# Cross-attention on 8 cores: value products of two key tiles side by side, a projection quarter between key scores, and query parts sent as they are written

## The chip, the cores and the metric

The kernel runs on all 8 cores of one Trainium2 chip. No core talks to another. Core c takes batch row c // 2 and half c % 2 of that row's 1024 queries, so each core has 512 queries against all 1024 keys. The metric is the device time in microseconds of the slowest core.

## The reference, cut to what matters

The inputs have 4 batch rows of 1024 queries and 1024 keys, model width 1024. There are 8 key/value heads, each with a group of 4 query heads of width 32.

```python
q = hidden_state @ Wq + bq                     # 1024 -> 32 heads of 32
k = encoder_hidden_state @ Wk + bk             # 1024 -> 8 heads of 32
v = encoder_hidden_state @ Wv + bv
scores = einsum('bkgld,bksd->bkgls', q, k) / sqrt(32) + mask
out = einsum('bkgls,bksd->bkgld', softmax(scores), v)
x = out.reshape(b, l, 1024) @ Wo + bo + hidden_state
return (x - mean(x)) * rsqrt(var(x) + 1e-6) * gamma + beta
```

All of it is float32. The mask of these inputs is zero everywhere, and the kernel takes the branch without a mask after it has summed the mask's absolute values.

## The kernel before

**Precision.** A float32 operand is split into a high part in fp32r and a low part that is the rest. Projections are then three products (high by high, high by low, low by high). For the scores the parts are stacked on partitions: `q_stack` holds for each query head the rows q high, q high, q low (32 each) and two rows with the negated row maximum in a high and a low part; `k_stack` holds k high, k low, k high and two rows of ones.

**Stages.** First the key projection, the query projections of heads 0 and 1 and the value projection, with the first row maxima between them. Then a loop over 8 heads x (0 to 7) of 8 steps s, one key tile of 128 keys each (L523 to L557). Last the output projection and the normalisation (L559 on).

**One step on TensorE**, in order: key scores of query heads 0 and 1 (`score_k`, L472), the values of the key tile before (`times_v`, L483), key scores of query heads 2 and 3, then "ahead" work for the next heads. `score_k` writes 128 keys by 512 queries into one half of `sc_k`; there are two halves, so heads 2 and 3 wait for ScalarE's exponentials of heads 0 and 1, and heads 0 and 1 of the next step wait for those of 2 and 3. ScalarE (L684) writes each exponential to `probs[:, s, h]`.

**Values.** `times_v(x, s)` (L475) multiplies the four query heads of one tile by V: four matmuls (8 records in the trace) that stand side by side in the array, 32 columns each, and accumulate in `out_ps`. The last one raises `pv_done`. The values of tile 7 of a head stand in step 0 of the next head, so `pv_done` reaches 8(x+1) there.

**Ahead work.** `ahead(x, s)` names the row tiles of later heads whose row maxima are taken in this step, by `ROWS_AT` 1, 3, 2, 2, 1, 2, 2, 3 in steps 0 to 7. Each is a `score_q` (L418, two matmuls of 512 keys), and VectorE reduces it at L833. There are two buffers `sc_q`, so row r waits for the maximum of row r - 2 (`q_maxed`, L416). `begin_ahead` (L513) does the first of a step's rows and, in steps 6, 7, 0 and 1, one quarter of a later head's query projection (`q_terms`, six matmuls, L377). Then come the other rows of the step.

**Sums of the exponentials.** The softmax denominator needs the sum over all eight key tiles. GpSimd adds tile k to tile k+1 for k = 0 to 4 (L763 to L765), each addition in two pieces of 128x1024. The addition of tiles 0 and 1 waits until the values of both have been taken (`pv_done` of 8x + 2), for it overwrites tile 1. Tiles 6 and 7 are added by VectorE in two pieces (`add_pair`, L874), in step 0 of the next head once `pv_done` is 8(x+1). Then GpSimd adds its chain's end to that pair (L768 to L770), two pieces more, and in step 4 TensorE sums over the partitions (`sum_keys`, L496). For heads 0 to 4 GpSimd so has 12 pieces a head, for head 5 it has 10.

**VectorE's order** in a head: the pair and one row maximum in step 0, three maxima and the low part of q (`q_out`, L787) in step 1, two maxima and a split of Wq (L783) in step 2, maxima in steps 3 and 4, in step 5 the reciprocal of the sums (L849 to L854), the low part of the row maximum (L840) and more maxima.

**Queries to their stack.** ScalarE writes q high (L613, `q_out1`), VectorE q low (L787, `q_out2`). SyncE's queue then issues 12 copies of 64 KB to `q_stack` (L304), waiting for `q_out2` before the first of them. `store_max` (L306) copies the high and the low part of the negated maximum (L310) once both are there.

Of the kernel before, what the change touches and what calls it, by code (L numbers as in the profile page):

```python
# [31 lines left out]
ST = L // P  # L32
# [9 lines left out]
R = R3 + 2  # L42


PAIR_AT, TURN_AT, WIDE_AT = 0, 5, 6
NORM_AT, SCALE_AT, SPLIT_AT = [5] * 7 + [3], [5] * 7 + [4], [5] * 7 + [5]
QUARTERS = 4
# [61 lines left out]
def cross_attention(nc, xT, x_rows, ctxT, mask, maskT, wq, wk, wv, bq, bk, bv, wo, bo, gamma, beta, identity, out):  # L109
# [3 lines left out]
    with ExitStack() as st:  # L113
# [92 lines left out]
        q_out1, q_out2, k_out1, k_out2, v_added = sem("q_out1"), sem("q_out2"), sem("k_out1"), sem("k_out2"), sem("v_added")  # L206
# [6 lines left out]
        max_turned, max_high, max_ready = sem("max_turned"), sem("max_high"), sem("max_ready")  # L213
# [11 lines left out]
        LAST = NX - 1  # L225
# [32 lines left out]
        def _(sp):  # L258
# [36 lines left out]

            def stack_q(m):

                sp.wait_ge(q_out2, m + 1)
                if m == 0:
                    sp.wait_ge(k_projected, 4)  # L300
                wait(sp, k_scored, EXPS * (m - 2))
                for row, part in enumerate((q_out_hi, q_out_hi, q_out_lo)):
                    for h in range(HEADS):
                        sp.dma_start(f32(q_stack[m % 3][row * D:(row + 1) * D, h]), f32(part[h * D:(h + 1) * D])).then_inc(q_loaded[m % 3], 16)  # L304

            def store_max(x):  # L306

                sp.wait_ge(max_ready, x + 1)
                for part in range(2):
                    sp.dma_start(f32(q_stack[x % 3][R3 + part:R3 + part + 1]).rearrange("o h (t l) -> o (h t) l", l=P),  # L310
                                 f32(neg_max_t[max_rows(x), part])).then_inc(nm_loaded[x % 3], 16)

# [50 lines left out]
        def _(pe):  # L363
# [111 lines left out]
            def times_v(x, s):  # L475

                pe.wait_ge(exp_done, EXPS * x + HEADS * (s + 1))
                if s == 0:
                    wait(pe, raw_out, x)
                    if x == 0:  # L480
                        pe.wait_ge(flag_step, 1)
                for h in range(HEADS):
                    last = nc.tensor.matmul(out_ps[h * D:(h + 1) * D], v_sb[:, s, x * D:(x + 1) * D], probs[:, s, h],  # L483
                                            start=s == 0, stop=s == ST - 1, tile_position=(0, h * D))
                last.then_inc(pv_done, 1)
# [15 lines left out]
            def sum_last(s):  # L501

                for tile in LAST_PARTS.get(s, ()):
                    if tile == LAST_PARTS[5][0]:
                        pe.wait_ge(sums_read, LAST)
                    if tile == CHAINS[LAST]:
                        pe.wait_ge(key_added, ADD_PIECES * added(NX))
                    for h in range(HEADS):
                        last = nc.tensor.matmul(misc[h * D:(h + 1) * D], ones[:], probs[:, tile, h], start=tile == LAST_PARTS[5][0],
                                                stop=tile == CHAINS[LAST], tile_position=(0, h * D))  # L510
                    last.then_inc(last_summed, 1)

            def begin_ahead(x, s, rows):  # L513
# [3 lines left out]
                if s in Q_AT:  # L517
                    m = x + Q_FIRST - (s in Q_AT[2:])
                    if m < NX:
                        q_terms(m, Q_AT.index(s))  # L520

            pe.wait_ge(v_added, ST)
            for x in range(NX):  # L523
                for s in range(ST):
                    if s == 0:
                        pe.wait_ge(nm_loaded[x % 3], ring(x, 3, 32))
                    rows = ahead(x, s)
                    score_k(x, s, 0)
                    score_k(x, s, 1)
                    if wide(x, s):  # L530
                        score_k(x, s, 2)
                        score_k(x, s, 3)
                    if s > 0:
                        times_v(x, s - 1)
                        if x == LAST:
                            sum_last(s)
                    elif x > 0:
                        times_v(x - 1, ST - 1)
                    if x > 0 and len(SUMS_AT[x - 1]) == 1 and s == SUMS_AT[x - 1][0]:
                        sum_keys(x - 1, 0)  # L540
                    if s == TURN_AT and x < LAST:
                        turn_max(x + 1)
                    if (x, s) == (0, 0):
                        begin_ahead(x, s, rows)
                    if not wide(x, s):
                        score_k(x, s, 2)
                        score_k(x, s, 3)
                    if (x, s) != (0, 0):
                        begin_ahead(x, s, rows)
                    for ahead_x, r in rows[1:2]:  # L550
                        score_q(ahead_x, r)
                    if x > 0 and len(SUMS_AT[x - 1]) > 1:
                        for n, at_s in enumerate(SUMS_AT[x - 1]):
                            if at_s == s:
                                sum_keys(x - 1, n)
                    for ahead_x, r in rows[2:]:
                        score_q(ahead_x, r)  # L557
# [502 lines left out]
```

## Time and profile before

Three timed runs gave 381.64, 382.26 and 382.26 us. The profiled execution took 382.0 us on the device.

| what | core 2, the slowest |
|---|---|
| profiled execution's own time | 382.0 us |
| span, first to last instruction | 380.2 us (all cores 378.1 to 380.2) |
| PE busy | 357.5 us, 94% |
| DVE busy | 296.4 us, 78% |
| ACT busy | 204.8 us, 54% |
| POOL busy | 224.2 us, 59% |
| mean granted TensorE clock | 0.988 (all cores 0.988 to 0.994; core 1 has 0.994) |

The engines are PE (TensorE), PEld (its weight loads), DVE (VectorE), ACT (ScalarE), POOL (GpSimd) and SP (SyncE). A merged record such as "x8" gives the start of the first instruction and the time to the end of the last. A bracket gives the engine's idle time before the record and what ended it. PE's records overlap, as matmuls are pipelined; the distance from one start to the next is what a matmul costs.

### The profile page before, as it was taken

The page shows a single profiled execution, that of the slowest core. Times are in us where ns is not written, and L with a number is a line of the kernel's source. Part 1 is how long each engine was busy: PE and PEld are TensorE (multiplying, and loading weights), DVE is VectorE, ACT ScalarE, POOL GpSimd, SP SyncE. Part 2 cuts the span into 40 slices and gives each one's busy share as a digit, 9 for nine tenths or more (in the row PEclk, how much of TensorE's full clock was granted, in tenths as well). Part 3 has the DMA queues.
Part 4 walks back from the last instruction along what each step waited for, and adds up shares of the span by engine and source line. Part 5 has one row for each costly group of instructions (what it writes and reads, how often), then busy time and mean ns, then how long its engine had stood idle before and what let it go on. Part 6 is the DMA issues. An engine that isn't in the chain of part 4 may idle for free.

```text
span 380.2 us, 5142 instructions; the slowest of 8 cores (378.1 to 380.2 us)
## 1 busy us (share of the span) xinstructions
PE 357.5 (94%) x1826; PEld 219.0 (58%) x1826; DVE 296.4 (78%) x432; ACT 204.8 (54%) x364; POOL 224.2 (59%) x93
## 2 busy tenths in 40 slices
PE   1999999979989999999999999999899999999992
PEld 1878899855456546546544653664344333478881
DVE  2496569985958997997999799797796549994974
ACT  3575583315756666666666666466575787530000
POOL 0000510000997999799799799979949949950000
PEclk9999999999999999999999999999899999999997
DMA  6999886300320130040022002003495330000121
GB/s 185 271 297 279 225 233 144 105 3 2 73 69 0 44 98 3 7 131 3 1 71 71 2 22 64 0 2 83 124 278 209 91 134 2 0 0 2 55 110 55
DMA packets 15740, 33.72 MB, mean 89 GB/s; under 512 B 3296, under 2 KB 4832, under 8 KB 15456
## 3 DMA queue, kind: packets, MB, share of 16 engines
q1 hardware_dynamic: 15712, 33.38, 30.9%
q8 instruction: 14, 0.23, 0.3%
q14 instruction: 14, 0.11, 0.1%
HBM read 22.75 MB, written 2.10 MB: 65 GB/s over the span
## 4 chain that ended last, share of the span: by engine, by line
PE 70%; DVE 13%; SPq 6%; issue 5%; DMA 4%; ACT 1%; DVEq 0%
PE sc_q L418 14%; PE sc_k L472 13%; PE out_misc L483 12%; PE out_misc L377 9%; DVE junk L833 4%; SPq L304 4%; PE out_misc L443 3%; PE sc_k L377 3%; PE sc_q L563 3%; PE out_misc L563 3%; PE sc_k L563 3%; PE sc_k L443 3%; DMA x_raw<-xT 3%; PE sc_q L392 2%; DVE wo_hi L883 1%
## 5 line engine op out<-in xcount | busy, mean ns | idle before, releaser
L757 POOL TENSOR_TENSOR probs<-probs 128x1024 f32<-128x1024 f32 x84 | 204.8, 2458 | 72.0 <-PE out_misc L483 55.8
L833 DVE CUSTOM_DVE_ANT_0 junk<-sc_q,mask_q 128x1024 bf16<-128x1024 f32 x122 | 145.4, 1219 | 35.5 <-PE sc_q L418 32.6
L684 ACT ACTIVATE probs<-sc_k 128x512 f32<-128x512 f32 x236 | 128.4, 597 | 81.7 <-PE sc_k L472 81.2
L472 PE MATMUL sc_k<-q_stack,k_stack 98*128 98x512 f32 x236 | 84.7, 435 | 1.0 <-ACT probs L684 1.0
L418 PE MATMUL sc_q<-k_stack,q_stack 96*128 96x512 f32 x256 | 77.3, 403 | 6.0 <-DVE row_max L833 2.8
L472 PEld LDWEIGHTS sc_k<-q_stack,k_stack 98*128 98x128 f32 x236 | 40.1, 190 | 62.4 <-ACT probs L684 53.7
L483 PE MATMUL out_misc<-probs,v_sb 128*32 128x512 f32 x512 | 69.1, 612 | 0.1
L418 PEld LDWEIGHTS sc_q<-k_stack,q_stack 96*128 96x128 f32 x256 | 45.4, 189 | 21.1 <-DVE row_max L833 6.6
L750 POOL MEMSET k_stack<- 2x8192 f32 x1 | 6.9, 6940 | 41.8 <-DVE wv_lo L811 41.8
L874 DVE TENSOR_TENSOR probs<-probs 128x1024 f32<-128x1024 f32 x14 | 24.8, 1804 | 5.0 <-PE out_misc L483 5.0
L483 PEld LDWEIGHTS out_misc<-probs,v_sb 128*32 128x32 f32 x512 | 10.2, 108 | 20.5 <-issue 19.8
L392 PE MATMUL sc_q<-ctx_hi,wk_hi 128*128 128x512 f32 x32 | 13.6, 426 | 7.6 <-ACT ctx_hi L629 7.6
L377 PE MATMUL out_misc<-x_hi,wq_hi 128*128 128x512 f32 x48 | 18.9, 394 | 0.0
L377 PE MATMUL out_misc<-x_hi,wq_lo 128*128 128x512 f32 x48 | 18.9, 394 | 0.0
L783 DVE TENSOR_TENSOR wq_lo<-wq_raw,wq_hi 128x1024 fp32r<-128x1024 f32 x8 | 16.3, 2038 | 3.2 <-ACT wq_hi L605 3.2
L377 PE MATMUL out_misc<-x_lo,wq_hi 128*128 128x512 f32 x48 | 18.8, 391 | 0.0
L744 ACT ACTIVATE std<-mv,eps 128x1 f32<-128x1 f32 x4 | 1.2, 296 | 31.3 <-DVE mv L984 31.3
L805 DVE TENSOR_TENSOR ctx_lo<-ctx_raw,ctx_hi 128x512 fp32r<-128x512 f32 x16 | 10.9, 692 | 7.7 <-ACT ctx_hi L629 7.6
L629 ACT ACTIVATE ctx_hi<-ctx_raw 128x512 fp32r<-128x512 f32 x16 | 10.1, 633 | 8.4 <-DMA ctx_raw<-ctxT 7.9
L563 PE MATMUL sc_q<-over_probs,k_stack 128*128 128x512 f32 x60 | 14.1, 392 | 0.3 <-DVE over_probs L890 0.3
L392 PE MATMUL sc_q<-ctx_hi,wk_lo 128*128 128x512 f32 x32 | 13.4, 419 | 0.0
L563 PEld LDWEIGHTS sc_q<-over_probs,k_stack 128*128 128x128 f32 x60 | 11.2, 188 | 3.1 <-DVE over_probs L890 0.8
(110 smaller groups left out, 474.0 us busy)
## 6 DMA issues: line engine op xcount, KB each, us to landing
ctx_raw<-ctxT SPq DMA_DIRECT2D x16, 256.0 KB, 9.2
wq_raw<-wq SPq DMA_DIRECT2D x8, 512.0 KB, 4.0
q_stack<-q_out_hi SPq DMA_DIRECT2D x64, 64.0 KB, 2.0
wo_raw<-wo SPq DMA_DIRECT2D x8, 512.0 KB, 12.1
x_raw<-xT SPq DMA_DIRECT2D x4, 512.0 KB, 10.8
mask_q<-mask SPq DMA_DIRECT2D x4, 512.0 KB, 12.7
q_stack<-q_out_lo SPq DMA_DIRECT2D x32, 64.0 KB, 2.0
x_res<-x_rows SPq DMA_DIRECT2D x1, 2048.0 KB, 10.9
```

Source lines behind the costliest of these rows:

```text
L377: last = nc.tensor.matmul(q_bank(m), (wq_hi, wq_lo)[w][wq_slot(m)][:, k], a[:, k], start=n == 0, stop=n == len(terms) - 1)
L392: nc.tensor.matmul(bank[2 * m + f], w[:, k, m * P:(m + 1) * P], ctx_hi[:, k, keys], start=k == 0 and n == 0, stop=False)
L418: last = nc.tensor.matmul(sc_q[r % 2][:, f * CH:(f + 1) * CH], q_stack[x % 3][0:R3, h, t * P:(t + 1) * P], k_stack[0:R3, x, f * CH:(f + 1) ...
L443: last = nc.tensor.matmul(v_bank(t), a[:, k, keys], w[:, k], start=n == 0, stop=n == len(terms) - 1)
L472: nc.tensor.matmul(k_bank(x, s, h), k_stack[0:R, x, s * P:(s + 1) * P], q_stack[x % 3][0:R, h], start=True, stop=True).then_inc(k_scored, 1)
L483: last = nc.tensor.matmul(out_ps[h * D:(h + 1) * D], v_sb[:, s, x * D:(x + 1) * D], probs[:, s, h], start=s == 0, stop=s == ST - 1, tile_p ...
L563: last = nc.tensor.matmul(tiles[t][:, cols], o_split[:, g, a, rows], (wo_first, wo_second)[w][g][:, cols], start=g == 0 and i == 0, stop=g ...
L684: nc.scalar.activation(probs[:, s, h], k_bank(x, s, h), ACT.Exp).then_inc(exp_done, 1)
L757: nc.gpsimd.tensor_tensor(flat(to)[:, cols], flat(tile)[:, cols], flat(to)[:, cols], ALU.add).then_inc(key_added, 1)
L783: nc.vector.tensor_tensor(wq_lo[wq_slot(m)][:], wq_raw[:], f32(wq_hi[wq_slot(m)][:]), ALU.subtract).then_inc(wq_lo_done, 1)
L833: nc.vector.tensor_tensor_reduce(out=(early_junk if early and r % 2 else junk[r % 2])[:], in0=sc_q[r % 2][:], in1=mask_q[:, t], scale=1.0, ...
L874: nc.vector.tensor_tensor(flat(ST - 1)[:, cols], flat(ST - 2)[:, cols], flat(ST - 1)[:, cols], ALU.add).then_inc(pair_added, 1)
```

## The change

`values(x, s)` takes over the placing of the value products. Counting heads from 0 and with `PAIRED` = 6: steps 7 of heads 0 to 4 and steps 1 of heads 0 to 5 have none. Step 0 of heads 1 to 5 has tiles 6 and 7 of the head before, one directly behind the other, and step 2 of heads 0 to 5 has tiles 0 and 1. All other steps, and heads 6 and 7 whole, stay as they were (the values of tile 6 of head 5 stand in step 7). In the steps that have lost their values, `begin_ahead` (one row and one projection quarter where there is one) moves from behind the second pair of key scores to between the two pairs. On SyncE's queue the eight copies of q high now wait for `q_out1` alone and the four of q low for `q_out2`; the high part of the negated maximum waits for `max_high` alone, the low part for `max_ready`.

```diff
--- before.py
+++ after.py
@@ -42,6 +42,7 @@
 R = R3 + 2
 
 
+PAIRED = 6
 PAIR_AT, TURN_AT, WIDE_AT = 0, 5, 6
 NORM_AT, SCALE_AT, SPLIT_AT = [5] * 7 + [3], [5] * 7 + [4], [5] * 7 + [5]
 QUARTERS = 4
@@ -295,18 +296,20 @@
 
             def stack_q(m):
 
-                sp.wait_ge(q_out2, m + 1)
+                sp.wait_ge(q_out1, m + 1)
                 if m == 0:
                     sp.wait_ge(k_projected, 4)
                 wait(sp, k_scored, EXPS * (m - 2))
                 for row, part in enumerate((q_out_hi, q_out_hi, q_out_lo)):
+                    if row == 2:
+                        sp.wait_ge(q_out2, m + 1)
                     for h in range(HEADS):
                         sp.dma_start(f32(q_stack[m % 3][row * D:(row + 1) * D, h]), f32(part[h * D:(h + 1) * D])).then_inc(q_loaded[m % 3], 16)
 
             def store_max(x):
 
-                sp.wait_ge(max_ready, x + 1)
-                for part in range(2):
+                for part, written in enumerate((max_high, max_ready)):
+                    sp.wait_ge(written, x + 1)
                     sp.dma_start(f32(q_stack[x % 3][R3 + part:R3 + part + 1]).rearrange("o h (t l) -> o (h t) l", l=P),
                                  f32(neg_max_t[max_rows(x), part])).then_inc(nm_loaded[x % 3], 16)
 
@@ -519,6 +522,18 @@
                     if m < NX:
                         q_terms(m, Q_AT.index(s))
 
+            def values(x, s):
+
+                if s == 0 and 0 < x < PAIRED:
+                    times_v(x - 1, ST - 2)
+                if s == 0 and x > 0:
+                    times_v(x - 1, ST - 1)
+                if s == 2 and x < PAIRED:
+                    times_v(x, 0)
+                if s > 1 or (s == 1 and x >= PAIRED):
+                    if s < ST - 1 or x + 1 >= PAIRED:
+                        times_v(x, s - 1)
+
             pe.wait_ge(v_added, ST)
             for x in range(NX):
                 for s in range(ST):
@@ -530,22 +545,20 @@
                     if wide(x, s):
                         score_k(x, s, 2)
                         score_k(x, s, 3)
-                    if s > 0:
-                        times_v(x, s - 1)
-                        if x == LAST:
-                            sum_last(s)
-                    elif x > 0:
-                        times_v(x - 1, ST - 1)
+                    values(x, s)
+                    if x == LAST and s > 0:
+                        sum_last(s)
                     if x > 0 and len(SUMS_AT[x - 1]) == 1 and s == SUMS_AT[x - 1][0]:
                         sum_keys(x - 1, 0)
                     if s == TURN_AT and x < LAST:
                         turn_max(x + 1)
-                    if (x, s) == (0, 0):
+                    between = s in (1, ST - 1) and x + (s > 1) < PAIRED or (x, s) == (0, 0)
+                    if between:
                         begin_ahead(x, s, rows)
                     if not wide(x, s):
                         score_k(x, s, 2)
                         score_k(x, s, 3)
-                    if (x, s) != (0, 0):
+                    if not between:
                         begin_ahead(x, s, rows)
                     for ahead_x, r in rows[1:2]:
                         score_q(ahead_x, r)
```

## Rows read from the trace of the kernel before

**Rows 1.** waits of core 2, whole span: us in total, times, longest; releaser behind the arrow

```profile
PEld out_misc L483 <- issue: 19.8, 61, 0.7
```

**Rows 2.** timeline of GpSimd, core 2: start us, us, instruction, count [idle before, releaser]

```profile
94.57 25.07 POOL L757 TENSOR_TENSOR probs<-probs 128x1024 f32<-128x1024 f32 x10 [45.42 <-PE out_misc L483]
121.94 4.74 POOL L757 TENSOR_TENSOR probs<-probs 128x1024 f32<-128x1024 f32 x2 [2.30 <-DVE probs L874]
126.88 25.09 POOL L757 TENSOR_TENSOR probs<-probs 128x1024 f32<-128x1024 f32 x10 [0.20 <-PE out_misc L483]
...
186.57 30.00 POOL L757 TENSOR_TENSOR probs<-probs 128x1024 f32<-128x1024 f32 x12 [2.30 <-DVE probs L874]
218.88 29.97 POOL L757 TENSOR_TENSOR probs<-probs 128x1024 f32<-128x1024 f32 x12 [2.30 <-DVE probs L874]
251.15 29.10 POOL L757 TENSOR_TENSOR probs<-probs 128x1024 f32<-128x1024 f32 x12 [2.30 <-DVE probs L874]
285.26 19.37 POOL L757 TENSOR_TENSOR probs<-probs 128x1024 f32<-128x1024 f32 x8 [5.00 <-PE out_misc L483]
```

**Rows 3.** timelines of core 2, head 3, steps 0 to 2

```profile
182.58 3.92 DVE L874 TENSOR_TENSOR probs<-probs 128x1024 f32<-128x1024 f32 x2
...
186.42 1.21 DVE L833 CUSTOM_DVE_ANT_0 junk<-sc_q,mask_q 128x1024 bf16<-128x1024 f32 x1
...
188.84 0.30 PEld L418 LDWEIGHTS sc_q<-k_stack,q_stack 96*128 96x128 f32 x2 [0.32 <-DVE row_max L833]
...
189.42 0.63 PE L472 MATMUL sc_k<-q_stack,k_stack 98*128 98x512 f32 x2
...
189.98 1.06 PE L483 MATMUL out_misc<-probs,v_sb 128*32 128x512 f32 x8
...
191.47 4.75 POOL L757 TENSOR_TENSOR probs<-probs 128x1024 f32<-128x1024 f32 x2
```

**Rows 4.** timeline of PE, core 2: value groups alone and ahead of another group

```profile
196.18 1.06 PE L483 MATMUL out_misc<-probs,v_sb 128*32 128x512 f32 x8
197.07 1.04 PE L496 MATMUL out_misc<-probs,ones 128*32 128x512 f32 x8
...
213.10 1.06 PE L483 MATMUL out_misc<-probs,v_sb 128*32 128x512 f32 x8
214.09 0.72 PE L472 MATMUL sc_k<-q_stack,k_stack 98*128 98x512 f32 x2
```

**Rows 5.** timeline of PE, core 2, head 0, steps 1, 2 and 5

```profile
88.51 1.07 PE L483 MATMUL out_misc<-probs,v_sb 128*32 128x512 f32 x8
...
93.39 1.07 PE L483 MATMUL out_misc<-probs,v_sb 128*32 128x512 f32 x8
...
105.88 1.21 PE L418 MATMUL sc_q<-k_stack,q_stack 96*128 96x512 f32 x4 [1.21 <-DMA q_stack<-q_out_lo]
```

**Rows 6.** timelines of cores 1 and 2: VectorE and GpSimd additions side by side

```profile
276.91 1.30 DVE L874 TENSOR_TENSOR probs<-probs 128x1024 f32<-128x1024 f32 x1
...
277.09 3.37 POOL L757 TENSOR_TENSOR probs<-probs 128x1024 f32<-128x1024 f32 x1
...
329.30 3.31 DVE L890 TENSOR_TENSOR wo_lo<-wo_raw,wo_hi 128x1024 fp32r<-128x1024 f32 x1
...
331.48 3.39 POOL L774 TENSOR_TENSOR x_res<-x_res,bo_r 128x1024 f32<-128x1024 f32 x1
...
332.53 3.42 DVE L890 TENSOR_TENSOR over_probs<-wo_raw,over_probs 128x1024 fp32r<-128x1024 f32 x1
```

**Rows 7.** busy time by stretch, core 2: window, us, engines, granted clock, DMA share, GB/s

```profile
268.00:270.00 2.00, 1.17 (x3) 0.97 (x4) 2.00 (x4) 0.27 (x1) 2.00 (x2) 0.77 0.04 8
270.00:273.00 3.00, 3.00 (x12) 0.64 (x11) 1.66 (x4) 1.08 (x2) 2.86 (x3) 0.59 0.60 183
```

**Rows 8.** timeline of GpSimd, core 1, heads 5 and 6

```profile
250.32 30.13 POOL L757 TENSOR_TENSOR probs<-probs 128x1024 f32<-128x1024 f32 x12 [2.30 <-DVE probs L874]
282.86 19.34 POOL L757 TENSOR_TENSOR probs<-probs 128x1024 f32<-128x1024 f32 x8 [2.41 <-PE out_misc L483]
```

## The prediction, made before the changed kernel was run

> **What bounds the kernel now.** I read the page's busy shares first, then the waits, then the timeline of each engine over the eight heads. The shares say PE: 94% busy, and most of the chain that ended last is PE. The waits [rows 1] say something else. PE's only frequent idle kind is 61 short gaps ahead of value groups (0.32 us each, 19.8 / 61), while GpSimd, 59% busy over the whole span, waits in few places. So the next view is GpSimd's own timeline [rows 2]. From head 1 to head 5 it runs 12 half additions of `probs` in 30.0 us, waits 2.30 for VectorE's pair, and starts again. Call R the moment at which it restarts in a head: 121.94, one that repeats the pattern, 186.57, 218.88, 251.15; from 186.57 to 218.88 that is 32.31 and on average (251.15 - 121.94) / 4 = 32.30. Inside there is no other idle time except 0.20 in head 1. That cycle, not PE, sets the length of heads 1 to 4. Only after head 5 does GpSimd wait long for PE (5.00 at 285.26), and from there PE's order decides.
>
> How the two loops touch is read in head 3, R = 186.57 [rows 3]. VectorE starts the pair at 182.58, but its two pieces take 3.92, since GpSimd's last half addition of the chain (ending R - 2.30 = 184.27) has to finish first. The maxima D (186.42) and E follow the pair. PE's row G of step 1 waits for E: its weights load at 188.84, with 0.32 idle on VectorE. Then key scores 189.42 (R + 2.85), value group of tile 0 or 1 at 189.98 (R + 3.41). GpSimd needs the values of tile 1 for its third half addition, 191.47 (R + 4.90). From the start of that group to a waiting GpSimd's start it takes 94.57 - 93.39 = 1.18 [rows 2, 5], so it was free to go at R + 4.59 and is held by its own two half additions; the slack is 0.31.
>
> **The change part by part.**
>
> *Fewer switches on PE.* A value group costs 213.10 to 214.09 = 0.99, but 0.89 when another group of that form follows (196.18 to 197.07) [rows 4]. With the 0.10 drain before a group and the 0.11 lost behind it, one merge saves about 0.31, the size of the gap in rows 1. There are 11 merges: 5 in steps 0, 6 in steps 2. That is 3.4 us of PE time. In heads 1 to 4 it lies in PE's share of a cycle that GpSimd sets, so I cost it at nothing there; were GpSimd's cycle not there, it would be the whole 3.4.
>
> *Values of tile 0 moved from step 1 to step 2.* This is the term that counts. Nothing in steps 0 and 1 moves the pair, D or E, which hang on GpSimd's end. So G's gate stays at R + 2.27 and step 2's scores at R + 2.85, although step 1 has lost a group: PE now only waits longer before G. Then the tile 0 group starts at R + 3.41, tile 1's at R + 3.41 + 0.89 = R + 4.30, and GpSimd may start its third half addition at R + 4.30 + 1.18 = R + 5.48 instead of R + 4.90. From there to the next R is 218.88 - 191.47 = 27.41. The cycle becomes 32.89 against 32.30, 0.59 more, four times (R of head 1 to R of head 5): 4 x 32.89 - 129.21 = +2.35. Bounds: 0 if the gate on G goes (then group 1 would be in time), 4 x 0.9 = 3.6 if the whole added group shows.
>
> Is PE early enough that the gate really binds? From step 2's scores to the end of tile 7's values it takes 214.09 - 189.42 = 24.67 before, and 24.67 + 0.89 - 0.31 = 25.25 after. From there to G stand 24 matmuls; one costs (4.88 - 1.00 - 0.21) / 16 = 0.23 by the two groups of rows 5 (93.39 - 88.51 = 4.88 with 16 matmuls and a group between), so 5.6. PE is at G at R + 2.85 + 25.25 + 5.6 = R + 33.7, which is the next R + 0.8, and the gate is at the next R + 2.27. It binds by 1.5 us.
>
> *Head 5.* Its R comes 2.35 late plus what head 0 gives. Its step 2 has the same gate, and behind it PE's order sets the end, so tile 0's group shows whole: +0.89. Values 5 to 7 of head 5 stay where they were.
>
> *Head 0.* There is no pair yet, VectorE isn't behind, and PE decides. Step 1 loses 1.00 + 0.21, step 2 gains 0.89, so GpSimd starts about 0.3 earlier than 94.57. Bounds -0.3 and 0.
>
> *Quarter and row between the key scores.* Same matmuls. In steps 7 and 1 they take the cover's place that the values had for the exponentials (8 matmuls, 1.8 us, against a group of 1.0), so no score waits longer. The quarter ends earlier, and with it q high, which nothing urgent reads. Cost 0.
>
> *Copies of q high on SyncE's queue.* Eight copies move ahead by the time between q high and q low. Behind them are the four of q low, the load of Wq and the copies of the maximum; all come earlier or when they did, as no wait is added that ends later than `q_out2` did. What it can give back is the stall in head 0, 1.21 us at 105.88 [rows 5]. That is PE time ahead of the first pair, and the pair waits for GpSimd (25.07 us of additions from 94.57, ending 119.64). So 0, and at most -1.2 if that cover went.
>
> *Pair.* PE asks for the pair at the next R - 4.8 (R + 28.1) or a little later; GpSimd's last half addition starts about R - 4.7. In head 1, with the stall gone, the request is earlier. Then VectorE's first piece may slip in ahead of that half. Core 1 shows it once in head 6: piece 276.91 for 1.30, GpSimd's half at 277.09 stretched to 3.37 [rows 6]. The second piece should then wait for that half, as the two engines alternate from 329.30 on (3.31, 3.39, 3.42). The order changes, the sum 2.4 + 2.3 doesn't: 0.
>
> The Trainium skill, SBUF — State Buffer, section Who interferes with whom, has it that the two engines' additions exclude each other for a whole instruction and that the order of issue decides. By that rule GpSimd's waiting half goes before VectorE's second piece, and the sum stays at 384.9; were VectorE to keep the ports over both pieces, the second rival's time would come.
>
> **The sum.** -0.3 + 2.35 + 0.89 = +2.9 on the profiled execution's 382.0 (span 380.2 and 1.8 around it) gives 384.9. The median of the three runs, 382.26, lies 0.26 above that execution. I give 385.0.
>
> **The rivals.**
>
> *PE is the bound after all: faster.* All 11 merges show, and the stall of head 0: 382.0 - 3.4 - 1.2 = 377.4. For it: the 94%. Against it: the same 30.0 + 2.30 cycle without idle time five times. Chance 0.04.
>
> *Both pieces of the pair go ahead of GpSimd's last half: faster.* It decides if VectorE keeps the turn for its second piece. Then D and E come 2.4 us earlier against R, tile 1's values are in time, the cycle stays 32.3, and in head 5 PE is at G only at R - 0.1, so scores at R + 0.5 instead of R + 2.85. Change: -0.3 - 2.35 + 0.89 = -1.8, so 380.2. For it: the request is near that boundary. Against it: the alternation in rows 6. Chance 0.08.
>
> *The third half addition isn't held: no change.* If it reads the counter earlier than I count, only -0.3 + 0.89 remain, 382.6. Against it: the 0.20 wait in head 1 and the 1.18. Chance 0.06.
>
> *The clock falls: slower still.* In core 2 the granted clock was 0.77 and 0.59 in two stretches from 268 to 273 [rows 7], a mix of the full 2.4 and the half 1.2 GHz; in the first of them PE was busy for only 1.17 of 2.00 us. Core 1, mean clock 0.994, shows what it costs: its GpSimd restarts at 282.86 against 285.26, of which 251.15 - 250.32 = 0.83 is an earlier R of head 5 [rows 2, 8]: the price is 1.6 us. With 1.5 us of idle time ahead of G in each of five heads, one or two more such falls give 386.6 to 388.2, five 393. Against it: the mean granted clock of 0.988, though the 61 gaps and the 1.21 of head 0 are in it. Chance 0.10.
>
> The Trainium skill, TensorE: Matmul & The Clock Gate, section HAM oscillation, warns of this: idle gaps between bursts of matmuls bring the clock down again each time. [...]
>
> **How the numbers follow.** Forecast 0.70, with its own range of 383.8 to 386.0 (gate or counter off by 0.2 in each of five heads). The rivals as above, 0.02 for others. 382.6 to 387.2 leaves out the two faster rivals (0.12), about half of the clock's and little else. Within 0.2%, 0.76 us, is what a measurement can't tell from no change. Faster 0.12, same 0.06, slower 0.82.
>
> **What would show it.** GpSimd restarting every 32.9 us with a wait of about 0.6 on PE's values ahead of its third half addition in heads 1 to 5; PE idle about 1.5 us before F and G of step 1, released by VectorE's maxima; the stall at 105.88 gone without an earlier restart in head 1. Wrong would be: a cycle of 32.3 or less, a wait for the pair of far less than 2.3, no wait before G, or a lower granted clock in heads 1 to 4.

## The result, and the profile after

The changed kernel takes 386.78 us (median of 4 runs, 385.14 to 387.57), the kernel before 381.98 beside it (4 runs, 381.64 to 382.26). The ratio is 1.0121 with an interval of 1.0092 to 1.0149: 4.8 us slower, where the forecast had 2.9 on the profiled execution and 385.0 as the time. The sign came as forecast, and so did the wait behind the gate. The size did not: the time lies above the main case's own range (383.8 to 386.0), where the rival with the falling clock had put it (386.6 to 388.2). Four executions of the kernel before and one each of e1 and e3 below were in a slower state, with four cores at a lower granted clock and a time of 399 to 426 us; the medians in the table count them, and the ratios and the means by core leave them out.

The profiled execution took 387.57 us. The cores of the changed kernel, span and mean granted clock:

```profile
core 1: 380.9 us, clock 0.996
...
core 3: 381.5 us, clock 0.996
core 4: 385.8 us, clock 0.982
```

Before, the two cores with the highest mean clock (0.994), 1 and 7, had spans of 378.1 and 378.4, and the slowest had 380.2. So 2.8 to 3.1 us came to cores whose clock stayed up, and the slowest core lies 4.3 to 4.9 above them. It lay 1.8 to 2.1 above them before, too: six of the eight cores of the kernel before have one fall of the clock, in head 5 between 266 and 274 us (core 2's is in [rows 7]). The two parts are read one after the other.

**The part that every core has.** GpSimd on core 1, the changed kernel (start, us, count, idle before and who ended it):

```profile
120.07 4.72 POOL L770 TENSOR_TENSOR probs<-probs 128x1024 f32<-128x1024 f32 x2 [1.16 <-DVE probs L887]
125.50 25.11 POOL L770 TENSOR_TENSOR probs<-probs 128x1024 f32<-128x1024 f32 x10 [0.71 <-PE out_misc L486]
152.91 4.72 POOL L770 TENSOR_TENSOR probs<-probs 128x1024 f32<-128x1024 f32 x2 [2.30 <-DVE probs L887]
158.34 25.11 POOL L770 TENSOR_TENSOR probs<-probs 128x1024 f32<-128x1024 f32 x10 [0.71 <-PE out_misc L486]
...
251.38 4.72 POOL L770 TENSOR_TENSOR probs<-probs 128x1024 f32<-128x1024 f32 x2 [2.30 <-DVE probs L887]
256.81 24.20 POOL L770 TENSOR_TENSOR probs<-probs 128x1024 f32<-128x1024 f32 x10 [0.71 <-PE out_misc L486]
285.61 19.34 POOL L770 TENSOR_TENSOR probs<-probs 128x1024 f32<-128x1024 f32 x8 [4.59 <-PE out_misc L486]
```

Where [rows 2, 8] had one record of twelve half additions, each of heads 1 to 5 now has a record of two and one of ten: the third half addition waits 0.71 us for PE's values. The restarts lie (251.38 - 120.07) / 4 = 32.83 apart, against 32.30. PE around that wait, head 1 on core 3:

```profile
119.85 0.63 PE L475 MATMUL sc_k<-q_stack,k_stack 98*128 98x512 f32 x2
121.90 0.73 PE L421 MATMUL sc_q<-k_stack,q_stack 96*128 96x512 f32 x2 [1.42 <-DVE row_max L846]
123.04 0.73 PE L421 MATMUL sc_q<-k_stack,q_stack 96*128 96x512 f32 x2 [0.41 <-DVE row_max L846]
123.61 0.63 PE L475 MATMUL sc_k<-q_stack,k_stack 98*128 98x512 f32 x2
124.17 1.92 PE L486 MATMUL out_misc<-probs,v_sb 128*32 128x512 f32 x16
```

This answers [rows 3]. The rows F and G of step 1 wait for VectorE, 1.42 and 0.41 us. Behind G stand the key scores of step 2, and only then one record of 16: the values of tiles 0 and 1 together. With R = 120.78 on this core the scores are at R + 2.83 and the values at R + 3.39 (forecast 2.85 and 3.41).

**The part that only some cores have.** PE on core 4, the slowest, in the same place:

```profile
122.99 1.22 PE L421 MATMUL sc_q<-k_stack,q_stack 96*128 96x512 f32 x2 [0.41 <-DVE row_max L846]
124.01 1.05 PE L475 MATMUL sc_k<-q_stack,k_stack 98*128 98x512 f32 x2
125.00 3.64 PE L486 MATMUL out_misc<-probs,v_sb 128*32 128x512 f32 x16
128.57 1.18 PE L475 MATMUL sc_k<-q_stack,k_stack 98*128 98x512 f32 x2
```

The same 16 matmuls take 3.64 instead of 1.92. Busy time by stretch on core 4 says why (window, its length, busy us of PE, PEld, DVE, ACT, POOL, granted clock, DMA share, GB/s):

```profile
120.00:122.00 2.00, 0.54 (x3) 0.15 (x2) 2.00 (x4) 1.66 (x3) 1.27 (x1) 1.00 0.00 0
122.00:124.00 2.00, 1.59 (x4) 0.98 (x5) 2.00 (x3) 0.00 (x0) 2.00 (x2) 0.68 0.26 64
124.00:126.00 2.00, 2.00 (x11) 0.68 (x13) 1.68 (x5) 1.09 (x2) 1.42 (x1) 0.50 0.33 80
```

and on core 3:

```profile
120.00:122.00 2.00, 0.58 (x4) 0.15 (x2) 2.00 (x4) 1.66 (x3) 1.22 (x1) 1.00 0.00 0
122.00:124.00 2.00, 1.59 (x6) 0.87 (x6) 2.00 (x3) 0.00 (x0) 2.00 (x2) 1.00 0.25 61
```

On core 4 the clock goes to 0.50, which is 1.2 of 2.4 GHz, behind two microseconds in which PE was busy for 0.54; on core 3 it stays at 1.00 behind two with 0.58. All eight cores have these two waits of PE, 1.42 to 1.46 and 0.41 us, and six of them have a fall there. PE on core 1 of the kernel before was busy for all of 120 to 124 and had the full clock. The fall in head 5 that six cores had before is left on core 2 alone, and core 4 has a second one in head 4. What the falls cost stands on GpSimd's timeline of core 4:

```profile
128.75 25.09 POOL L770 TENSOR_TENSOR probs<-probs 128x1024 f32<-128x1024 f32 x10 [3.33 <-PE out_misc L486]
...
228.79 25.09 POOL L770 TENSOR_TENSOR probs<-probs 128x1024 f32<-128x1024 f32 x10 [2.40 <-PE out_misc L486]
```

3.33 and 2.40 instead of 0.71: 2.62 + 1.69 = 4.3 us, and 381.5 + 4.3 = 385.8, the span of core 4.

### The profile page after: what moved, and what is told of

Read it like the earlier page. It is cut to its first block, busy times and chain, and to the rows that moved or that the text cites. A ratio compares the mean times of both kernels' runs of the same rounds, so it can differ in the third digit from the quotient of the medians.

```text
span 385.8 us, 5142 instructions; the slowest of 8 cores (380.9 to 385.8 us)
## 1 busy us (share of the span) xinstructions
PE 358.2 (93%) x1826; PEld 220.5 (57%) x1826; DVE 299.9 (78%) x432; ACT 203.4 (53%) x364; POOL 226.1 (59%) x93
## 4 chain that ended last, share of the span: by engine, by line
PE 63%; DVE 21%; issue 9%; DMA 3%; SPq 2%; ACT 1%; DVEq 0%
PE sc_q L421 13%; PE out_misc L486 12%; PE sc_k L475 11%; DVE junk L846 9%; PE out_misc L380 5%; DVE probs L887 3%; PE out_misc L446 3%; PE sc_q L576 3%; DMA x_raw<-xT 3%; PE out_misc L576 3%; PE sc_k L576 3%; PE sc_k L446 3%; PE sc_k L380 2%; PE sc_q L395 2%; PE out_misc L499 2%
## 5 line engine op out<-in xcount | busy, mean ns | idle before, releaser
L421 PE MATMUL sc_q<-k_stack,q_stack 96*128 96x512 f32 x256 | 79.2, 406 | 10.4 <-DVE row_max L846 8.5
L475 PEld LDWEIGHTS sc_k<-q_stack,k_stack 98*128 98x128 f32 x236 | 41.2, 191 | 55.6 <-ACT probs L697 44.6
L887 DVE TENSOR_TENSOR probs<-probs 128x1024 f32<-128x1024 f32 x14 | 30.0, 2176 | 6.6 <-PE out_misc L486 6.6
L486 PEld LDWEIGHTS out_misc<-probs,v_sb 128*32 128x32 f32 x512 | 11.6, 111 | 24.0 <-issue 22.0
L796 DVE TENSOR_TENSOR wq_lo<-wq_raw,wq_hi 128x1024 fp32r<-128x1024 f32 x8 | 14.9, 1858 | 1.6 <-ACT wq_hi L618 1.6
```

Source lines behind the costliest of these rows:

```text
L421: last = nc.tensor.matmul(sc_q[r % 2][:, f * CH:(f + 1) * CH], q_stack[x % 3][0:R3, h, t * P:(t + 1) * P], k_stack[0:R3, x, f * CH:(f + 1) ...
L475: nc.tensor.matmul(k_bank(x, s, h), k_stack[0:R, x, s * P:(s + 1) * P], q_stack[x % 3][0:R, h], start=True, stop=True).then_inc(k_scored, 1)
L796: nc.vector.tensor_tensor(wq_lo[wq_slot(m)][:], wq_raw[:], f32(wq_hi[wq_slot(m)][:]), ALU.subtract).then_inc(wq_lo_done, 1)
L887: nc.vector.tensor_tensor(flat(ST - 1)[:, cols], flat(ST - 2)[:, cols], flat(ST - 1)[:, cols], ALU.add).then_inc(pair_added, 1)
```

## The experiments

Each kernel is compared with the kernel before, run beside it (382.17 us beside the first four, 382.85 beside the other four). As a single profile shows falls by chance, the table also takes every execution that enters the comparison: the mean span of the cores whose mean granted clock was 0.993 or more, the mean span of the slowest core, and how many cores of an execution had 0.987 or less. That last column counts only long or repeated falls, for a core with one short fall mostly has 0.988 to 0.992.

| kernel | median us, ratio and interval | high-clock cores, span us (number) | slowest core, us | cores at 0.987 or less |
|---|---|---|---|---|
| before, beside the first four | 382.17 | 378.1 (92) | 380.3 | 0.2 |
| e1_no_send | 386.48, 1.0111 [1.0084, 1.0138] | 381.1 (11) | 384.5 | 1.5 |
| e2_send_only | 381.40, 0.9982 [0.9964, 1.0001] | 377.7 (59) | 379.7 | 0 |
| e3_tiles67 | 380.58, 0.9960 [0.9942, 0.9978] | 377.2 (46) | 378.8 | 0 |
| e4_tiles01 | 385.47, 1.0084 [1.0059, 1.0110] | 380.9 (12) | 383.6 | 1.7 |
| before, beside the other four | 382.85 | 378.6 (68) | 380.8 | 0.3 |
| e5_after_adds5 | 386.33, 1.0104 [1.0082, 1.0127] | 381.4 (9) | 384.5 | 0.8 |
| e6_before_adds5 | 383.86, 1.0039 [1.0022, 1.0057] | 380.6 (76) | 382.0 | 0 |
| e7_after_row | 386.36, 1.0113 [1.0089, 1.0137] | 380.6 (6) | 384.5 | 3.3 |
| e10_tiles67_adds5 | 381.60, 0.9971 [0.9955, 0.9986] | 379.3 (75) | 379.9 | 0 |

The four executions of the changed kernel give 381.1 (6), 384.8 and 2.3 in the same columns. Cores below 0.993, of the eight of an execution: 3.6 and 3.8 before, 3.1 in e2 and 3.4 in e3, but 5.8 to 6.5 in the five kernels whose tiles 0 and 1 stand together, and 0.4 and 0.5 in e6 and e10.

### The parts of the change, one by one

**e1_no_send** is the changed kernel with SyncE's waits as before:

```diff
-                sp.wait_ge(q_out1, m + 1)
+                sp.wait_ge(q_out2, m + 1)
...
-                    if row == 2:
-                        sp.wait_ge(q_out2, m + 1)
...
-                for part, written in enumerate((max_high, max_ready)):
-                    sp.wait_ge(written, x + 1)
+                sp.wait_ge(max_ready, x + 1)
+                for part in range(2):
```

> The changed kernel with SyncE's waits as before (q high again waits for q low, the maximum's high part for its low part). Theory A, the gate: the values of tile 0 stand behind a row score that waits for VectorE, so GpSimd's third half addition waits about 0.7 us for PE in heads 1 to 5 and its restarts stay 32.8 us apart (before 32.3). Theory A also has the falls of the granted clock in head 1 come from PE's long wait ahead of the two late rows there, which the earlier sends make 1.2 us longer; so here few or no cores show a fall in head 1 and the time is 384.4 to 385.6 us. Rival B: the falls come with the gate itself, whatever the sends do; then 386 to 387.5 us with GpSimd waits over 2 us in head 1 on most cores. Rival C: the sends are what costs the time; then 382 us.

It took 386.48, above the 384.4 to 385.6 expected, and its interval is nearly that of the whole change: the copies sent early are not what costs, and the kernel has its falls without them. They don't make PE's wait in head 1 1.2 us longer either, as I had supposed: it is 1.24 us on core 3 of e1 and 1.44 on core 0, against 1.42 to 1.46. Where the falls stand does differ in the two profiles: in head 1 on two cores here against six, in head 5 on four against one. With one profile of each, whether the sends have a part in that isn't settled. Core 6 of e1 shows a fall in head 2:

```profile
160.39 25.09 POOL L768 TENSOR_TENSOR probs<-probs 128x1024 f32<-128x1024 f32 x10 [2.42 <-PE out_misc L484]
```

**e2_send_only** is the kernel before with the changed waits of SyncE, the same lines the other way round.

> The kernel before with the earlier sends alone. Theory A: the 1.2 us stall of PE in head 0 goes, but GpSimd's cycle is 32.3 us and hides it; restarts as before, time within 0.2% of before (381.3 to 382.7 us), PE waits ahead of the late rows of head 1 instead. Rival PE-bound: 1.2 us faster, 380.8. Rival C (the sends cost time): over 383 us.

It took 381.40, and the interval touches 1. Sending early is worth nothing to a fraction of a microsecond.

**e3_tiles67** is e2 with tiles 6 and 7 together in step 0 and the quarter of step 7 between the scores; tiles 0 and 1 stay in steps 1 and 2:

```diff
+                if s == 0 and 0 < x < PAIRED:
+                    times_v(x - 1, ST - 2)
+                if s == 0 and x > 0:
+                    times_v(x - 1, ST - 1)
+                if s > 0:
+                    if s < ST - 1 or x + 1 >= PAIRED:
+                        times_v(x, s - 1)
...
+                    between = s == ST - 1 and x + 1 < PAIRED or (x, s) == (0, 0)
```

> The changed kernel with the values of tiles 0 and 1 back in steps 1 and 2 and the quarter of step 1 behind the key scores again; only tiles 6 and 7 stand together, in step 0, with the quarter of step 7 between the key scores, and the earlier sends. Theory A: no gate on the value group that GpSimd needs, restarts 32.3 us apart, time 381.3 to 382.7 us although PE has 5 switches and a 1.2 us stall less. Rival PE-bound: 382.0 - 1.6 - 1.2 = 379.2. Rival D (a quarter between key scores costs time in itself): 0.3 us or more in each of five heads, over 383.5.

380.58 us, below the 381.3 to 382.7 expected: half of the change is faster than the kernel before, and it is the version that beats both. GpSimd on its core 2:

```profile
120.88 30.96 POOL L768 TENSOR_TENSOR probs<-probs 128x1024 f32<-128x1024 f32 x12 [1.17 <-DVE probs L885]
153.00 31.02 POOL L768 TENSOR_TENSOR probs<-probs 128x1024 f32<-128x1024 f32 x12 [1.16 <-DVE probs L885]
...
249.54 30.14 POOL L768 TENSOR_TENSOR probs<-probs 128x1024 f32<-128x1024 f32 x12 [1.17 <-DVE probs L885]
```

Twelve in one record, so no wait for tile 1's values. In all five heads the pair's first piece goes ahead of GpSimd's last half addition: the additions stretch to 31.0 and the wait shrinks to 1.16. The cycle is (249.54 - 120.88) / 4 = 32.17 against 32.30 [rows 2], 0.5 over four heads, which is what the cores with the high clock gained on e2 (377.7 to 377.2).

**e4_tiles01** is the changed kernel with only the other half: values of tiles 0 and 1 in step 2, those of tile 6 in step 7 as before.

```diff
-                if s == 0 and 0 < x < PAIRED:
-                    times_v(x - 1, ST - 2)
...
-                    if s < ST - 1 or x + 1 >= PAIRED:
-                        times_v(x, s - 1)
+                    times_v(x, s - 1)
...
-                    between = s in (1, ST - 1) and x + (s > 1) < PAIRED or (x, s) == (0, 0)
+                    between = s == 1 and x < PAIRED or (x, s) == (0, 0)
```

> The changed kernel with the values of tiles 6 and 7 back in steps 7 and 0; only tiles 0 and 1 stand together, in step 2, with the earlier sends. Theory A: GpSimd waits 0.7 us for PE in heads 1 to 5, restarts 32.8 us apart, and with falls of the clock in head 1 as in the changed kernel 384.9 to 387.5 us. Rival D: the cost is spread over both moves, then about 384. Rival PE-bound: 382.0 - 1.9 - 1.2 = 378.9.

385.47 us, within the expected 384.9 to 387.5, and GpSimd on core 3:

```profile
152.55 4.73 POOL L767 TENSOR_TENSOR probs<-probs 128x1024 f32<-128x1024 f32 x2 [2.30 <-DVE probs L884]
157.97 25.08 POOL L767 TENSOR_TENSOR probs<-probs 128x1024 f32<-128x1024 f32 x10 [0.69 <-PE out_misc L486]
185.35 4.74 POOL L767 TENSOR_TENSOR probs<-probs 128x1024 f32<-128x1024 f32 x2 [2.30 <-DVE probs L884]
```

The whole signature of the changed kernel is there: the wait of 0.7, the restarts 32.80 apart, the cores with a low clock. In the table e4 is 3.2 us above e2 on the high-clock cores (380.9 - 377.7), and e1, with tiles 6 and 7 as well, stands at 381.1. The gain of 0.5 that tiles 6 and 7 gave alone (377.7 to 377.2) doesn't show once tiles 0 and 1 are together.

### What closes the cycle

In **e5_after_adds5** GpSimd leaves out its two additions to the pair, and TensorE sums two groups instead, in steps 3 and 4:

```diff
-ADDS = [6] * (NX - 3) + [5, 4, 3]
-SUMS_AT = [(4,)] * (NX - 3) + [(3, 4), (3, 3, 3)]
+ADDS = [5] * (NX - 2) + [4, 3]
+SUMS_AT = [(3, 4)] * (NX - 2) + [(3, 3, 3)]
```

> The changed kernel, and GpSimd no longer adds its chain's end to the pair (10 half additions a head instead of 12); TensorE sums the two tiles in two groups of four, in steps 3 and 4, about 0.9 us more a head on PE. Theory A: VectorE's pair no longer waits for GpSimd, so the late rows of step 1 are in time, PE sets the pace, and the merged values show at last: about 4.6 us (11 x 0.31 + 1.2) below the kernel before with the same edit, 378 to 380 us, and no falls of the clock in heads 1 to 4. Rival E (the loss lies in PE's own order, GpSimd only follows): slower than the kernel before with the same edit by 2 us or more.

This was my largest miss. With a sixth of its work gone, GpSimd was to stop being the bound, at 378 to 380. The kernel took 386.33, 2.5 us above e6, the same edit on the kernel before, and six of its eight cores have a fall in head 1, where none was expected. That is the time that rival E had named. GpSimd, then VectorE, then PE on its core 1:

```profile
126.34 25.10 POOL L770 TENSOR_TENSOR probs<-probs 128x1024 f32<-128x1024 f32 x10 [6.60 <-PE out_misc L486]
159.16 25.12 POOL L770 TENSOR_TENSOR probs<-probs 128x1024 f32<-128x1024 f32 x10 [7.72 <-PE out_misc L486]
191.99 25.10 POOL L770 TENSOR_TENSOR probs<-probs 128x1024 f32<-128x1024 f32 x10 [7.72 <-PE out_misc L486]
```

```profile
149.60 4.06 DVE L887 TENSOR_TENSOR probs<-probs 128x1024 f32<-128x1024 f32 x2 [0.33 <-PE out_misc L486]
153.59 1.21 DVE L846 CUSTOM_DVE_ANT_0 junk<-sc_q,mask_q 128x1024 bf16<-128x1024 f32 x1
...
154.73 1.21 DVE L846 CUSTOM_DVE_ANT_0 junk<-sc_q,mask_q 128x1024 bf16<-128x1024 f32 x1
```

```profile
156.00 0.73 PE L421 MATMUL sc_q<-k_stack,q_stack 96*128 96x512 f32 x2 [0.41 <-DVE row_max L846]
156.57 0.63 PE L475 MATMUL sc_k<-q_stack,k_stack 98*128 98x512 f32 x2
157.12 1.93 PE L486 MATMUL out_misc<-probs,v_sb 128*32 128x512 f32 x16
```

GpSimd is idle for 7.7 us in each head, and its starts are still 159.16 - 126.34 = 32.82 and 32.83 apart. The loop can be walked in these rows. GpSimd starts its chain at 126.34 and ends at 151.44. VectorE's pair, asked for at 149.60, can end only behind that, and D starts at 153.59. E ends at 155.9, G runs at 156.00, the scores at 156.57, tile 0's values at 157.12, tile 1's 0.9 later. At 159.16 GpSimd may touch tile 1, and the loop is closed. GpSimd's two last additions aren't in it. In the changed kernel they run beside D, E and G and are done 0.71 us before the loop comes round. That the engine has 12 half additions was thus no longer the reason for its cycle, though its timeline looks almost as full as before. So GpSimd does follow PE's order, as rival E has it, but through a gate that VectorE opens, and VectorE waits for GpSimd's chain in turn.

**e6_before_adds5** is the same edit on the kernel before, **e10_tiles67_adds5** on e3.

> The kernel before with the same edit: 10 half additions a head on GpSimd, two groups of sums on TensorE. Theory A: GpSimd's cycle of 32.3 us goes, PE's own 32.0 and the added group minus what fills a stall set about 32.5 a head, so 382 to 384 us. Rival E: as the kernel with the change minus 2 us or more.

> Tiles 6 and 7 together alone, with the earlier sends, and GpSimd's 10 half additions a head with two groups of sums on TensorE. Theory A: PE sets the pace, 5 switches and the 1.2 us stall fewer than the kernel before with the same edit: 2.8 us below it and about 1.9 us above the changed kernel with it. Rival E: the same as that or faster, since the moved values of tile 0 are the loss whatever GpSimd does.

They took 383.86 and 381.60. GpSimd on core 1 of e6:

```profile
158.72 25.11 POOL L757 TENSOR_TENSOR probs<-probs 128x1024 f32<-128x1024 f32 x10 [7.41 <-PE out_misc L483]
191.28 25.09 POOL L757 TENSOR_TENSOR probs<-probs 128x1024 f32<-128x1024 f32 x10 [7.44 <-PE out_misc L483]
```

and on core 2 of e10:

```profile
157.34 25.12 POOL L768 TENSOR_TENSOR probs<-probs 128x1024 f32<-128x1024 f32 x10 [7.10 <-PE out_misc L486]
189.57 25.10 POOL L768 TENSOR_TENSOR probs<-probs 128x1024 f32<-128x1024 f32 x10 [7.12 <-PE out_misc L486]
```

In e6 the values of tile 0 stand ahead of G, so the closed loop would be a value group shorter, 32.83 - 0.89 = 31.9. The measured starts are (256.31 - 126.23) / 4 = 32.52 apart: here PE sets the length, with one group of sums a head more than in the kernel before. In e10, with one merge a head, they are (253.99 - 125.13) / 4 = 32.22 apart, 0.30 less. That is the size of a merge, 0.31 by [rows 1, 4], seen as time for once, because PE is the bound; e10 also has the early sends and one quarter in another place, so the 0.30 is the merge's by its size and not by a run of its own. On the high-clock cores e10 is 380.6 - 379.3 = 1.3 us below e6: 4 x 0.30, and 0.12 from GpSimd's first start to its second (31.95 on this core of e6, 31.83 on this one of e10). The stall of 1.2 us in head 0, which the expectation also counted, isn't in it. The whole time fell by 2.26, where I had expected 2.8, and what the merges don't give lies in the slowest core: cores 2 and 6 of e6 have a fall of the clock between 106 and 112 us, behind that stall (1.32 us on core 2), and no core of e10 has any. That e10 came out 4.7 us below e5, which I had expected to be the faster by 1.9, is the miss of e5 once more and, again, what rival E had said.

### The gate on G taken away

**e7_after_row** is the changed kernel with one row of step 1 taken in step 4 instead, so that no third row stands ahead of the scores of step 2:

```diff
-ROWS_AT = [(1, 3, 2, 2, 1, 2, 2, 3)] * 5 + [(1, 3, 2, 2, 1, 3, 2, 2), (1, 2, 2, 2, 2, 0, 0, 0), (0,) * 8]
+ROWS_AT = [(1, 2, 2, 2, 2, 2, 2, 3)] * 5 + [(1, 2, 2, 2, 2, 3, 2, 2), (1, 2, 2, 2, 2, 0, 0, 0), (0,) * 8]
```

> The changed kernel with the third row score of step 1 moved to step 4 (rows 1, 2, 2, 2, 2, 2, 2, 3). Theory A: before the values of tiles 0 and 1 PE then waits for one row maximum behind the pair and not for two, is 1.1 us earlier, and GpSimd's third half addition no longer waits: restarts 32.2 to 32.3 us apart, 380.5 to 382.5 us. Rival E (step order itself): restarts stay 32.8 us apart, 385 or more.

The cycle answered and the time did not: 386.36, where 380.5 to 382.5 was expected. GpSimd restarts (251.02 - 121.39) / 4 = 32.41 apart on core 4 (32.27 in heads 1 and 2), its third half addition waits 0 to 0.5, and no core has a fall in head 1. But the cores at 0.993 or more still have 380.6, 2.0 above the kernel before (core 4, without any fall, 380.4), for heads 5 and 6 have kept their loss: from GpSimd's restart in head 5 to its start in head 6 core 4 needs 285.43 - 251.02 = 34.41, core 1 of the kernel before 32.54. And seven of eight cores have a fall in head 5, where six had one before the change. GpSimd there, core 6, which has a fall:

```profile
256.58 24.16 POOL L770 TENSOR_TENSOR probs<-probs 128x1024 f32<-128x1024 f32 x10 [0.52 <-PE out_misc L486]
288.47 19.35 POOL L770 TENSOR_TENSOR probs<-probs 128x1024 f32<-128x1024 f32 x8 [7.74 <-PE out_misc L486]
```

and core 4, which has none:

```profile
256.29 24.27 POOL L770 TENSOR_TENSOR probs<-probs 128x1024 f32<-128x1024 f32 x10 [0.52 <-PE out_misc L486]
285.43 19.36 POOL L770 TENSOR_TENSOR probs<-probs 128x1024 f32<-128x1024 f32 x8 [4.87 <-PE out_misc L486]
```

From start to start 31.89 against 29.14: the fall costs 2.75. Busy time by stretch on core 6, columns as above:

```profile
266.00:268.00 2.00, 1.35 (x12) 0.64 (x5) 1.97 (x6) 0.94 (x4) 1.86 (x2) 1.00 0.00 0
268.00:270.00 2.00, 1.25 (x5) 0.38 (x3) 1.97 (x5) 1.25 (x3) 2.00 (x2) 1.00 0.02 4
270.00:272.00 2.00, 1.15 (x3) 0.96 (x4) 2.00 (x4) 0.29 (x1) 1.86 (x2) 0.57 0.53 160
272.00:274.00 2.00, 2.00 (x11) 0.40 (x9) 1.68 (x4) 1.08 (x2) 2.00 (x2) 0.50 1.12 348
```

The second row of step 4 leaves VectorE late for step 5, PE waits for it in three places (0.65, 0.60 and 1.00 us), and behind two stretches of 1.35 and 1.25 us busy out of 2 the clock is down. The last of the three waits is in the changed kernel and in the kernel before too, at 1.00; the other two were there at most 0.19 and nothing. One gate had been exchanged for another.

## Why the prediction was right, and where it was not

**Head 0, -0.3.** From the first key scores to the first addition it took 11.20 us before and 10.91 after on core 1: -0.29. That core also began this stretch 0.70 earlier. Up to 25 us its PE waited 0.77 less for the low part of its inputs (0.20 against 0.27 and 0.70), which is no part of the change.

**Values of tile 0 behind the gate, +2.35.** Forecast cycle 32.89, measured 32.83, four times: 131.31 - 129.12 = +2.19 on core 1. Each link stands in the rows: scores at R + 2.83, values at R + 3.39, and a wait of 0.71 where 5.48 - 4.90 = 0.58 was forecast. The parts agree: with tiles 0 and 1 together the cycle is 32.8 (e1, e4), without them 32.3 or 32.2 (e2, e3). What was incomplete in this step is its picture of GpSimd's share. The prediction added the new wait to a cycle of twelve half additions. By e5 it is a loop of ten, the pair, two maxima, G and a merged value group, and the two further additions have 0.71 of room.

**PE's reserve ahead of G, 1.5 us.** It binds in every head, but the reserve varies: PE waits 1.42 + 0.41 in head 1 of core 3, and 0.45 + 0.41 in head 3 of core 1, a little over half of the 1.5.

**Head 5, +0.89.** Measured +0.86. PE on core 1 of the changed kernel, scores of steps 2 and 3:

```profile
254.22 0.63 PE L475 MATMUL sc_k<-q_stack,k_stack 98*128 98x512 f32 x2
...
258.13 0.67 PE L475 MATMUL sc_k<-q_stack,k_stack 98*128 98x512 f32 x2
```

3.91 us, where core 1 before has 253.16 and 256.21 there, 3.05.

**Head 6, not in the sum.** From those scores of step 3 to GpSimd's start in head 6 core 1 needs 285.61 - 258.13 = 27.48 after and 282.86 - 256.21 = 26.65 before: +0.83 that no step of the prediction had. VectorE's pair of head 5 on core 1:

```profile
278.85 3.26 DVE L887 TENSOR_TENSOR probs<-probs 128x1024 f32<-128x1024 f32 x1
282.03 1.21 DVE L846 CUSTOM_DVE_ANT_0 junk<-sc_q,mask_q 128x1024 bf16<-128x1024 f32 x1
```

Its first piece takes 3.26 since GpSimd's chain ends later, and a row of step 1 then waits 1.03 us for the maximum. Before, that piece slipped in ahead at 276.91 [rows 6]. From tile 1's permission in head 5 to GpSimd's start in head 6 it is also 28.8 in e5, e6 and e10 (28.85, 28.85, 28.82), all with the chain's start set by PE. That the chain's end is the cause is read from these rows and wasn't tried by itself.

**Pair, 0.** The first piece did slip in ahead in head 1 ("1.16 <-DVE" for "2.30"), and the second waited: GpSimd's ten take 26.06 there, on core 3, instead of 25.1. The sum fell by only 0.14, in e3 by 0.13 in each head. So the rival with both pieces ahead is out in this kernel. A wait for the pair far below 2.3 stood among the signs of being wrong; here it was one of these and no loss of the gate. The Trainium skill, SBUF — State Buffer, section Who interferes with whom, calls the shared port pair of the two engines an exclusive lock. The trace agrees: a piece of VectorE takes 3.26 us in one head, a half of GpSimd 3.37 [rows 6] in another, while the other engine's instruction keeps its length.

**Merges and copies, 0.** Right in both: the stall of head 0 is gone on cores 1 and 2 and GpSimd's restart is no earlier for it, e2 moves nothing that can be told from no change, and the gain of tiles 6 and 7 disappears behind the loop (e4 380.9, e1 381.1). Its worth in PE time agrees with e10, 0.30 for the 0.31 forecast.

**The sum for cores whose clock stays up** is then -1.13 at the restart of head 1 (-0.70, -0.29 and, for the pair's slip, -0.14), +2.19, +1.69 over heads 5 and 6, +0.05 behind: 2.8, which is 380.9 - 378.1. Over all executions e1, which differs from the change in nothing that matters, has 381.1 - 378.1 = 3.0 on such cores. The forecast of +2.9 held for them, though as a sum in which head 6 was missing and the early start of core 1 stood against it.

**The clock: the term mis-sized.** A lower clock in heads 1 to 4 stood among the signs of being wrong, and it came. I had left the falls to a rival with a chance of 0.10, at 1.6 us each, and the main case at none more than before. The 380.2 that the forecast started from already holds one fall, core 2's in head 5. Core 4 now has two, of 2.62 and 1.69, and none in head 5: 380.2 + 2.9 + 4.3 - 1.6 = 385.8, its span. They came on top of the main case, as the rival describes: one costs 1.69, or 2.62 where the half clock held for longer. Over the executions of e1 the slowest core lies 384.5 - 381.1 = 3.3 us above the high-clock cores, of the kernel before 2.2. This 1.1 us, with the 3.0 above, makes 4.2 of e1's difference, and the measured medians differ by 4.3. What led me to 0.10 was the mean granted clock before, 0.988, taken to say that 61 gaps of 0.3 and a stall of 1.2 had done no harm. But that mean holds a fall, and six of the eight cores had one behind a single wait of 1.00 us [rows 7]. The chance should have come from this and from what was new: a wait of 1.4 us and one of 0.4 close behind it, in the same place on all eight cores. A maximum is taken over the eight, so a fall that each core may or may not have reaches the metric nearly always. The Trainium skill, TensorE: Matmul & The Clock Gate, section HAM oscillation, describes a kernel in which each idle gap between bursts of matmuls brings the clock down; its gaps are waits for DMA, longer than PE's waits in the heads here. The trace agrees only in part: with waits of 1.42 to 1.46 us in head 1 six cores of the changed kernel fall and cores 1 and 3 don't, and in heads 2 to 5 only two cores fall, so the five falls of the prediction came on no core.

**What stays open.** Why the same gap brings the clock down on one core and not on the next isn't explained by any row here. Which wait must go for all falls to go was not settled: e7 moved the row to step 4 and met new waits, and a version with that row in step 2, behind the merged values, was not run. Nor was one in which GpSimd's additions are shortened on both kernels, which would show whether the new order of steps is the faster one when no loop holds it; that it costs only by the loop is argued from e5's rows and from e10, not shown for tiles 0 and 1. Falls were seen in the profile of one execution for each kernel; the counts by core in the table are all that speaks for the others.

## What to carry to other kernels

Moving work behind an instruction that waits puts the wait in front of that work: ask which group of a merged pair had been ahead of a gate, and who waits for it. When an engine's timeline is full in every cycle, walk the loop through all engines before calling it the bound: here GpSimd lost 4.7 us of work a head and the cycle stayed at 32.83. A saving on PE is time only where PE sets the cycle, and each new wait of PE is to be weighed by its place on all cores, for one fall of the clock cost as much as five to eight merges give.

## What the runs showed of the hardware

- The granted clock went to half behind a stretch of 2 us with PE busy for 0.54 (core 4) and, in the same place, on five more cores; it stayed at full on the two others behind the same instructions (0.58 on core 3). In the kernel before six of eight cores fell behind a wait of 1.00 us in head 5. The fall cost 1.69 us in one head and 2.62 in another, and the closed loop gave nothing of it back (381.5 + 4.3 = 385.8).
- Beside one of GpSimd's half additions (2.4 us), a piece of VectorE's addition of 1.2 us took up to 3.26 us. Where the piece came first, GpSimd's ten halves took 26.06 instead of 25.1 and the two engines went one for one; e3 shows it in all five heads (twelve halves in 31.0 instead of 30.0).
- Two value groups back to back took 1.92 us for their 16 matmuls, two apart cost 0.3 us more, as far as e6 and e10 differ by that alone (32.52 against 32.22 a head).
